# Recommendation tower: unread products in TensorE's prologue waits, another order of table splits, and last rows turned into other PSUM banks

### What is the reference?

```python
e = jnp.stack([tbl_f[ids[:, f]] for f in range(26)], axis=1)      # 2048 x 26 x 128
combined = jnp.concatenate([dense[:, None, :], e], axis=1)        # 27 rows
dots = jnp.einsum('bfd,bgd->bfg', combined, combined)[:, IU0, IU1] # 351 pairs
h = jnp.concatenate([dense, dots, dense], axis=1)
h = jnp.maximum(h @ W_top1 + b_top1, 0.0)   # 607 -> 512
h = jnp.maximum(h @ W_top2 + b_top2, 0.0)   # 512 -> 256
y = h @ W_top3                              # 256 -> 1
```

### What was edited?

1. `keep_busy` lets TensorE make products into a PSUM region that the next couple's first product overwrites: 26 of the identity before couple 0, and 16 of the first or second table before couples 1, 2 and 4.
2. VectorE splits tables 7 and 9 one one-hot piece earlier in its order.
3. In the last tile the second half's cold rows are turned before the first half's dots, into banks 0, 1, 6, 7, after all hot rows were stored; VectorE stores its share before its other work.

```diff
+LAST_COLD_PS = [COLD_PS[0], [0, 1, 6, 7]]
 ...
-                store_cold(i, N_COLD, N_COLD + 2)
+                store_cold(i, N_COLD, N_COLD + 2, last=last)      # ScalarE
 ...
                 if not first:
-                    store_cold(i, 0)
+                    store_cold(i, 0, last)                        # VectorE
+                if last:
+                    store_cold(i, 1, last)
 ...
-                store_cold(i, 1)
+                if not last:
+                    store_cold(i, 1, last)
 ...
-            for t in range(3, len(HOT) - 1):
+            for t in range(3, 6):
                 split_low(t)
                 make_onehot(0, True, 2 * t + 1, 2 * t + 2)
-            split_low(len(HOT) - 1)
-            make_onehot(0, True, PIECES - 1)
+            split_low(6)
+            make_onehot(0, True, 13)
+            split_low(7)
+            make_onehot(0, True, 14, 15, 16)
+            split_low(8)
+            make_onehot(0, True, 17)
+            split_low(9)
+            make_onehot(0, True, 18, 19)
 ...
+            def keep_busy(a, table):
+                o = ps[:, couple_banks(a, True).start, 0:SUPER]
+                if a == COUPLES - 1:
+                    pe.wait_ge(hot_stored, a - 1)
+                if table is None:
+                    for _ in range(26):
+                        pe.matmul(o[:, 0:128], ident[:, :], ident[:, :], start=True, stop=True)
+                else:
+                    rows = hot_hi[:, table, 0:2, :].rearrange("p c d -> p (c d)")
+                    for _ in range(16):
+                        pe.matmul(o, hot_hi[:, table, 0, :], rows, start=True, stop=True)
 ...
-            def turn_cold(i, h):
+            def turn_cold(i, h, last=False):
+                if last:
+                    pe.wait_ge(hot_stored, SUPERS * COUPLES)
                 for b in range(N_COLD):
-                    bank = cold_bank(h * N_COLD + b)
+                    bank = cold_bank(h * N_COLD + b, last)
 ...
                 with pe.If(i < SUPERS - 1):
                     read_hot(i + 1, False, 0, 1)
+                with pe.If(i > SUPERS - 2):
+                    turn_cold(i, 1, True)
                 multiply_rows(i, 0)
                 with pe.If(i < SUPERS - 1):
                     read_hot(i + 1, False, 2)
-                turn_cold(i, 1)
-                with pe.If(i < SUPERS - 1):
+                    turn_cold(i, 1)
                     read_hot(i + 1, False, 3, 4)
                 multiply_rows(i, 1)
 ...
-            late = 3 * PIECES_OF_COUPLE
-            read_hot(0, True, *range(late))
+            keep_busy(0, None)
+            read_couple(0)
+            keep_busy(1, 0)
+            read_couple(1)
+            keep_busy(2, 1)
+            read_couple(2)
 
             pe.wait_ge(hot_stored, 2)
             turn_cold(0, 0)
-            read_hot(0, True, *range(late, PIECES))
+            read_couple(3)
+            keep_busy(4, 0)
+            read_couple(4)
```

More of the change, by code:

```diff
@@ L268, in _, with cold_bank, cold_store @@
                             ).then_inc(gathered[h][b], 16)
-        def cold_bank(m):
+        def cold_bank(m, last):
             h, b = divmod(m, N_COLD)
-            return COLD_PS[h][b]
-        def cold_store(m):
+            return (LAST_COLD_PS if last else COLD_PS)[h][b]
+        def cold_store(m, last):
             h, b = divmod(m, N_COLD)
             slots = COLD_BANKS[b]
-            src = ps[:, cold_bank(m), 0:len(slots) * 128].rearrange("d (r b) -> d r b", b=128)
+            src = ps[:, cold_bank(m, last), 0:len(slots) * 128].rearrange("d (r b) -> d r b", b=128)
             return x[:, h * HALF:(h + 1) * HALF, 1 + slots[0]:2 + slots[-1]].rearrange("d b r -> d r b"), src
@@ L335, in split_table, with store_cold @@
                 act.activation(hot_hi[:, t].rearrange("p c d -> p (c d)"), staged[t], ACT.Copy).then_inc(hi_ready, 1)
-            def store_cold(i, *banks):
+            def store_cold(i, *banks, last=False):
                 for m in banks:
                     act.wait_ge(cold_turned, i * COLD_TURNS + m + 1)
-                    act.activation(*cold_store(m), ACT.Copy).then_inc(cold_stored[m % 2], 1)
+                    act.activation(*cold_store(m, last), ACT.Copy).then_inc(cold_stored[m % 2], 1)
             def place_dense(i):
@@ L466, in make_onehot, with store_cold_bank, store_cold @@
                     done.then_inc(onehot_ready, 1)
-            def store_cold_bank(i, m):
+            def store_cold_bank(i, m, last=False):
                 dve.wait_ge(cold_turned, i * COLD_TURNS + m + 1)
-                dve.tensor_copy(*cold_store(m)).then_inc(cold_stored[m % 2], 1)
-            def store_cold(i, h):
+                dve.tensor_copy(*cold_store(m, last)).then_inc(cold_stored[m % 2], 1)
+            def store_cold(i, h, last):
                 for m in range(h * N_COLD + 1, (h + 1) * N_COLD, 2):
-                    store_cold_bank(i, m)
+                    store_cold_bank(i, m, last)
             def supertile(i, first, last):
@@ L769, in _, with read_couple @@
             pe.wait_ge(constant_row_ready, 2)
-            late = 3 * PIECES_OF_COUPLE
-            read_hot(0, True, *range(late))
+            def read_couple(a):
+                read_hot(0, True, *range(a * PIECES_OF_COUPLE, (a + 1) * PIECES_OF_COUPLE))
+            keep_busy(0, None)
[4 more added lines that the diff above has]
+            read_couple(2)
             pe.wait_ge(hot_stored, 2)
             turn_cold(0, 0)
-            read_hot(0, True, *range(late, PIECES))
+            read_couple(3)
+            keep_busy(4, 0)
+            read_couple(4)
             with nc.Fori(0, SUPERS, engines=bass.OrderedEngineSet([mybir.EngineType.PE]),
```

### Where does the old version spend its time?

The page is one execution under the profiler, slowest core; times in us unless marked ns, Lnnn a source line. Parts: engine busy times, 40 slices in busy tenths (PEclk is TensorE's granted clock), DMA queues, the critical chain, the costliest instruction groups (busy, mean ns, idle before and its releaser), DMA issues.

```text
span 361.1 us, 14622 instructions
## 1 busy us (share of the span) xinstructions
PE 323.3 (90%) x6292; PEld 310.7 (86%) x6292; DVE 266.3 (74%) x551; ACT 143.2 (40%) x296; POOL 254.5 (70%) x263
## 2 busy tenths in 40 slices
PE   0569668899999999999999999999999999999677
PEld 0559658799889998899889998999889998999576
DVE  4899969578779688677779687677779687673642
ACT  2326633432336162532336252522345252522632
POOL 6887777777777777777777777777777777777000
PEclk9998898999999999999999999999999999999999
DMA  7997952243224232243224232243224232212000
GB/s 170 260 244 199 295 163 67 55 145 111 67 51 138 51 111 65 58 138 109 65 51 138 59 108 67 55 134 109 65 55 141 54 106 66 51 51 57 9 0 3
DMA packets 14783, 35.56 MB, mean 98 GB/s; under 512 B 5464, under 2 KB 6616, under 8 KB 14768
## 3 DMA queue, kind: packets, MB, share of 16 engines
q0 software_dynamic: 8192, 16.79, 18.0%
q1 hardware_dynamic: 6576, 18.57, 17.4%
HBM read 35.34 MB, written 0.01 MB: 98 GB/s over the span
## 4 chain that ended last, share of the span: by engine, by line
PE 83%; DVE 6%; issue 5%; ACT 3%; DMA 2%; SPq 0%; DVEq 0%; ACTq 0%
PE ps L601 41%; PE ps L650 14%; PE ps L635 7%; PE ps L608 6%; PE ps L613 6%; PE ps L609 6%; DVE onehot L462 4%; PE ps L675 1%; DMA hot_index<-hot_ids_dram 1%; ACT x_cols L340 1%; DMA gram_or_hidden<-tbl_dram 1%; DVE hot_lo L431 1%; PE ps L725 1%; ACT x_cols L331 1%; ACT pairs_or_weighed L348 0%
## 5 line engine op out<-in xcount | busy, mean ns | idle before, releaser
L265 POOL DMA_INDIRECT cold_rows<-tbl_dram,index x256 | 253.7, 991 | 79.2 <-issue 75.9
L601 PE MATMUL ps<-onehot,hot_hi 125*128 125x256 f32 x640 | 164.8, 295 | 20.8 <-DVE hot_lo L431 16.4
L462 DVE TENSOR_SCALAR onehot<-hot_index,row_number 125x512 fp32r<-125x512 int32 x320 | 166.2, 519 | 20.9 <-DMA hot_index<-hot_ids_dram 3.4
L601 PE MATMUL ps<-onehot,hot_lo 125*128 125x256 f32 x640 | 161.0, 289 | 0.0
L601 PEld LDWEIGHTS ps<-onehot,hot_hi 125*128 125x128 f32 x640 | 126.5, 198 | 22.7 <-issue 14.8
L601 PEld LDWEIGHTS ps<-onehot,hot_lo 125*128 125x128 f32 x640 | 126.8, 198 | 0.0
L331 ACT ACTIVATE x_cols<-ps 128x512 f32<-128x512 f32 x40 | 49.4, 1235 | 44.2 <-PE ps L601 41.8
L650 PE MATMUL ps<-x_cols 128*26 128x26 f32 x4096 | 51.7, 193 | 13.0 <-issue 6.3
L650 PEld LDWEIGHTS ps<-x_cols 128*26 128x26 f32 x4096 | 43.4, 103 | 22.4 <-issue 20.0
L340 ACT ACTIVATE x_cols<-ps 128x512 f32<-128x512 f32 x33 | 38.1, 1268 | 39.8 <-PE ps L635 39.8
L470 DVE COPY x_cols<-ps 128x512 f32<-128x512 f32 x31 | 35.1, 1221 | 8.5 <-PE ps L635 8.5
(11 more groups left out here) (61 smaller groups left out, 264.1 us busy)
## 6 DMA issues: line engine op xcount, KB each, us to landing
hot_index<-hot_ids_dram SPq DMA_DIRECT2D x7, 768.0 KB
cold_rows<-tbl_dram,index POOLq DMA_INDIRECT x256, 2.5
hot_index<-hot_ids_dram SPq DMA_DIRECT2D x7, 512.0 KB
pairs_or_weighed<-tbl_dram SPq DMA_DIRECT2D x3, 448.0 KB
gram_or_hidden<-tbl_dram SPq DMA_DIRECT2D x3, 448.0 KB
hot_index<-hot_ids_dram SPq DMA_DIRECT2D x5, 256.0 KB, 12.0
dense_rows<-dense_dram SPq DMA_DIRECT2D x8, 128.0 KB
cold_rows<-tbl_dram SPq DMA_DIRECT2D x2, 448.0 KB
```

What stands on the lines that cost most here:

```text
L265: pool.indirect_dma_start(cold_rows[:, h, slot, :], None, tables[COLD[slot]], bass.IndirectOffsetOnAxis(ap=index[:, i, at:at + 1], axis=0) ...
L462: done = dve.tensor_scalar(onehot[:, g % RING, e].rearrange("p t b -> p (t b)"), both, row_number[0:HOT_ROWS, c:c + 1], None, ALU.is_equal)
L601: done = pe.matmul(o, part[:, 2 * a + t, c, :], onehot[:, g % RING, e, t, :], start=c == 0 and part is hot_hi, stop=c == HOT_CHUNKS - 1 an ...
```

### What were the times without the change?

| what | value |
|---|---|
| median of 3 runs | 364.65 us (364.32 to 366.66) |
| profiled execution: its time / its span | 362.87 us / 361.1 us |
| TensorE matmul busy | 323.3 us (90%) |
| VectorE busy | 266.3 us (74%) |
| ScalarE busy | 143.2 us (40%) |
| GpSimd busy | 254.5 us (70%), 256 gathers |
| mean granted TensorE clock | 0.986 of full |

### Did it help?

Faster: a run takes 1.3% less time than it did.

The changed kernel takes 360.58 us (359.67 to 361.13) against 364.65 us before (364.32 to 366.66): ratio 0.9871, 95% interval 0.9844 to 0.9899, so 4.1 us faster. The spans alone would therefore mislead, and the traces are compared stretch by stretch.

What follows compares the result with a forecast made beforehand. The prediction took the end to have two feeders, TensorE's hot products and GpSimd's last gathered rows. With most of the prologue's lead lost, 364.65 us less 3.4 from the last tile gave 361.3; it predicted 361.2 us, range 359.2 to 363.2.

Steps and rivals of the forecast that it cites:

- this term: Last tile: second dots start at 340.4 instead of 343.77 us, 3.4 us sooner, with everything behind keeping its length.
- The wait: Last tile, before: ScalarE's stores of the second half's turned rows (340.30 to 342.53) held the second dots until 343.77 us.
- the start of the tile: Last tile: rows turned as they land, about 336.2 to 336.8 us; first dots follow, to 339.2.
- The prologue's lead: Prologue: first stage ends some 3 to 5 us sooner, most of it expected to be lost.
- That step: After the prologue: GpSimd's gathers end no sooner, so TensorE arrives early and waits for the last rows.
- the prologue's price: Prologue: first stage ends 3 to 5 us sooner; last table's transfer is released about 2 us earlier.
- the sum: Whole kernel: 364.65 us less 3.4 from the last tile is 361.3 us.
- The strongest danger: Last tile: TensorE, idle before the last gather lands, meets a lower clock; both halves' dots at half rate, about 366 us.

### Why was the prediction right?

**The main cause is the last tile, as forecast.** The change turns the last tile's second half of gathered rows before the first half's dots, into banks that are free by then, so that the stores run beside those dots. In the profile this took the stretch between the second transpositions of the last two tiles from 36.48 to 33.34 us. With the last tile's change alone and the old prologue it was 33.35 us, and the kernel took 0.989 (0.9805 to 0.9975) of the time before; with the prologue's change alone it was 37.03 us, and the ratio was 0.9973 (0.9935 to 1.0011). The forecast of this term was 3.4 us less; it measured 3.1.

**That the total met is in part luck.** The forecast of 361.2 us put all of the gain into the last tile and nothing into the rest; 360.58 was measured. The medians moved by 4.1 us and the last tile gives 3.1 of them. In the two profiled executions the second transposition of the last tile moved by only 1.7 us (346.15 to 344.41), because TensorE ended its hot products 1.3 us later than before (334.99 against 333.66). The forecast had given 0.44 to a gain of over 1% and 0.51 to a change within 1%.

**The wait was named in half, and the start of the tile was not.** The prediction said that ScalarE's stores held the second dots until 343.77 us. They ended at 342.53. VectorE's two stores, which stood behind its first transposition and ran from 341.51 to 343.67, ended last, and the dots wait for both. So the part of the change that lets VectorE store before its other work was needed as well: with ScalarE's stores alone out of the way, the old stores of VectorE would still have held the dots until 343.67. No run separates the two parts. The prediction also let the tile begin when the last gather landed, at about 336.2 us, with TensorE idle until then. In the trace TensorE began the turns at 334.99 us, as soon as its hot products ended, and made all 32 in 3.49 us without a wait; the last gather had started at 334.12, and its rows were needed only for the last bank. The first dots came at 338.54, not 336.8, and the second at 342.02, not 340.4. Counted from the end of the hot products, the second transposition came after 12.5 us before and after 9.4 us now.

**The prologue's lead was lost, but not where the prediction put it.** It said that TensorE would arrive early and wait for the gathers, because GpSimd could not end sooner. That step failed. No wait for a gather stands in TensorE's list. GpSimd waited for TensorE instead (6 times, 4.7 us in all, of which 1.8 are the 0.30 us that stand before nearly every gather), and its last gather moved with TensorE: 333.34 us before, 334.12 after, 336.95 with the last tile's change alone, when the second tile's second transposition came at 107.64, 108.39 and 110.88. So in these executions GpSimd followed. That it could have ended sooner than before is not shown: in the kernel before its waits were only 0.3 us beyond the usual gap, and in all four other kernels it ended later, so a lead that TensorE kept might still have met it.

What the trace of the changed kernel shows in its place: couple 4's store came 2.2 us sooner (44.23 against 46.39), the first tile's second transposition 1.6 us sooner (65.97 against 67.56), and the second tile's 0.75 us later (108.39 against 107.64). In the first tile TensorE waited 0.44 us for a transposition and 0.25 us for stores, both of VectorE. Of the 2.3 us lost behind it, an estimate of 1.5 us is the clock: some 16 hot products at 66.3 to 69.5 us were 0.214 us apart, where before they were 0.12 us apart, behind a gap of 1.70 us in the dots that no wait explains. The lead is not needed for that: with the old prologue and the new last tile the clock fell at the same place. That the gap pulls the clock down is argued from the order of events, and its length alone did not decide it here: the clock fell behind one of 1.33 us in that kernel and stayed full behind one of 1.42 with the new order of splits but without the unread products.

**Two halves of the prologue's price were mis-sized.** The prediction expected the first stage to end 3 to 5 us sooner, and the last table's transfer to be released about 2 us earlier. In the changed kernel these were 2.2 and 1.3 us; with the prologue's change alone the stage ended no sooner (46.42 us against 46.39) and the transfer started 1.1 us later. The new order of splits did not bring the table sooner: it landed at 37.69, 39.88 and 39.24 us in the three kernels with it, and at 37.71 and 37.70 in the two without. In the changed kernel the DMA engines were busy 0.83 of 30 to 35 us instead of 0.55, and the transfer took 5.12 us instead of 3.82. The unread products did what the clock shows: from 40 to 45 us, where couple 4's products lie, it was 1.00 instead of 0.68, and with the new last tile and the new order of splits but without them it was 0.50. From the landing of the last table to the store of couple 4 it took 6.5 us in both kernels that had them, and 8.5 to 9.1 us in the three that had not.

**One cost was not in the sum.** In the loop each tile took 40.54 us in the changed kernel against 40.41 before; without the last tile's change it stayed at 40.39. Over the five tiles that is 0.65 us (0.8 to 1.0 in the other two kernels with the new branches). In the code these tiles differ only in TensorE's branches: one over the early turn, taken in all tiles but the last, and two others merged. The Trainium skill, page "Runtime: NRT & Kernel Launch", section "Instruction fetch mechanics", says that a taken branch whose target lies outside the window of instructions already fetched costs a fetch of the target before execution goes on. The trace does not bear that out here: from 108 to 310 us the instruction queues moved 2 packets in the changed kernel and 3 before, and not one for each tile. With the last tile's change alone TensorE waited some 0.2 us for VectorE's stores before the second dots of four tiles, which it did in neither kernel with the old branches; in the changed kernel no single wait stands out. So the added time goes with the new branches, and how it comes about stays open.

**What stays open.** The medians moved by 4.1 us; the last tile gives 3.1 and the loop takes about 0.65, which leaves some 1.6 us, an estimate, that no stretch explains. It cannot simply be given to the prologue: with the last tile's change alone the ratio of 0.989 is nearly as good as 0.9871 for all, and with the last tile's change and the new order but without the unread products it was 0.9863 (0.9783 to 0.9943). The prologue alone measured about 1 us less, with no change inside the interval. The strongest danger that the prediction named, a lower clock in the last tile, did not come with the new last tile: the granted clock was 1.00 from 330 us to 359 us, and there was no idle stretch before the last rows to set it off. With the prologue's change and the old last tile it did come: the second dots, behind an idle stretch of 2.04 us, ran at 0.63 and took 2.92 us instead of 2.35, although the clock had stayed full behind 2.03 us in the kernel before. That accounts for the 37.03 us of this stretch instead of 36.48.

### What carries over to other kernels?

In a last tile with nothing left to fill the waits, look for what stands serially only because of the order that the loop needed: here turning and storing the second half beside the first half's dots was worth 3.1 us of 365. When a chain ends in an "issue" that nothing explains, look at everything the instruction waits for: here ScalarE's stores ended 1.2 us before the dots began and VectorE's 0.1 us before. Before calling a flat-out engine a wall, ask which engine releases it: here the gathers, whose waits looked tiny, came later whenever TensorE did. A transfer that is released sooner while the DMA engines are busy need not land sooner: the last table, released 1.3 us earlier, landed at 37.69 us and not at 37.71.

### What did the runs show that was not expected?

In tile 0 TensorE stood for 2.84 and 1.70 us in the middle of a half tile's dots, with no wait shown (2.89 and 1.34 us before), and such gaps do not come in later tiles; a low clock followed the second one in the changed kernel (0.66 at 65 to 70 us) and not before. One transfer of instructions (16 KB) falls into the first gap in each of the five kernels profiled and none into the second, so the first may be a wait for instructions; no run tests it. Tiles with the new branches, which are decided the same way in seven of eight tiles, took 0.13 to 0.2 us longer. And the five profiles reached the second tile's second transposition between 107.6 and 110.9 us, in an order that follows no part of the change (12 of 13 runs of the kernel before spread from 362.91 to 368.01 us on one chip), while tile 6 to tile 7 repeated within 0.02 us in three kernels: a single span cannot judge a change of the last tile, its stretch can.
